# Dense operands on halves of the partitions, epsilon as a column of the product, and two roots in one GpSimd instruction

### What does this kernel compute?

```python
x = x + tanh(g_xattn[0]) * xattn0(layernorm(x), ctx)       # softmax attention + GELU MLP
x = x + tanh(g_ffn[0]) * ffn0(layernorm(x))                # three blocks: linear, layernorm, gelu, linear, residual
x = x + tanh(g_xattn[1]) * xattn1(layernorm(x), ctx)       # linear attention, below
x = x + tanh(g_ffn[1]) * experts(layernorm(x))             # 8 experts, top 2
...
# xattn1, 16 heads of 8 columns
qh = split(layernorm(q @ wq)); kh = split(layernorm(k @ wk)); vh = split(layernorm(v @ wv))
q_prime = relu(qh) + 1e-6
k_prime = (relu(kh) + 1e-6) * mask
kv = einsum('bhnd,bhne->bhde', k_prime, vh)
z = 1 / (einsum('bhnd,bhd->bhn', q_prime, k_prime.sum(-2)) + 1e-6)
att = einsum('bhnd,bhde,bhn->bhne', q_prime, kv, z)
att = att.reshape(bsz, -1, 128)       # heads and tokens mix: a row holds 16 tokens of one head
out = layernorm(att @ dense_w + dense_b)
```

### What was edited?

Dense layer: the operand AS holds half of the eight columns on the lower 64 partitions and the other half on the upper 64, for both sequences, so four tiles take the place of eight, and the dense product is done by four steps of two products with 64 tokens each, on either half of the output's partitions. The dense weights fit in one half-size load and one set of four centering products; the second set and its copy on ScalarE are gone. Both centered products of w1 move ahead of the dense product. Norm and attention products are repeated for the two halves. Epsilon: instead of a bias in the square, TensorE writes a further column into the sum, whose square is the epsilon; this adds a one-column product for y1, y2, q1 and the dense layer. The two powers of x2's variance (0.5 and -0.5) are one GpSimd instruction of two columns. The filling ahead of q1T is gone, the one ahead of x4 goes from 3 to 5 products.

```diff
+SUM_EPS = {"y1": FFN_EPS, "y2": FFN_EPS, "q1": FFN_EPS * LA_EPS, "dense": LA_EPS}
...
-IDLE = dict(x1=6, q1T_sb=1, x4=3, x4T=1)
+IDLE = dict(x1=6, x4=5, x4T=1)
...
-B_DW = (6, 0)
+B_DW = 6
...
-B_W1C = (1, 3)
+B_W1C = (0, 1)
 GATE0 = NCHUNK * 128
-RXW = 2 * D + 1
+RXW = 2 * D + 2
...
+            g.memset(rx[:, 2 * D:2 * D + 1], 0.0)
+            g.memset(rx[:, 2 * D + 1:RXW], 1.0 / D)
...
+            for i, eps in enumerate(SUM_EPS.values()):
+                g.memset(eps_col[:, i:i + 1], float(np.sqrt(eps * D)) / (D * EPS_K))
...
             v2 = variance("x2")
-            root("x2_std", v2, half).then_inc(M["ln_power"], 1)
-            pool.wait_ge(M["ln_power"], power("x2_std")[1])
+            i_std = POWERS.index("x2_std")
+            g.tensor_tensor(rstd[:, i_std:i_std + 2], v2.to_broadcast([TOK, 2]), half_pair[:], ALU.pow).then_inc(M["ln_power"], 2)
+            pool.wait_ge(M["ln_power"], power("x2")[1])
             g.tensor_tensor(scaled_eps[:], power("x2_std")[0], eps_y[:], ALU.mult).then_inc(M["scaled_eps"], 1)
-            root("x2", v2, neghalf).then_inc(M["ln_power"], 1)
             rstd_of("y0")
...
+            def eps_column(b, at, name):
+
+                i = list(SUM_EPS).index(name)
+                pe.matmul(ps[:, b, at:at + 1], epsmat[:], eps_col[:, i:i + 1], start=False, stop=False)
...
-            def dense_weights(hf):
+            def dense_weights():
 
                 for i in range(HALF):
-                    last = pe.matmul(ps[:, B_DW[hf], D * i:D * i + D], dense_wt[:, HALF * hf + i, :], center[:], start=True, stop=True)
+                    last = pe.matmul(ps[:, B_DW, D * i:D * i + D], dense_wt[:, i, :], center[:], start=True, stop=True)
                 last.then_inc(F["dense_w"], 1)
...
             centered_row(bank(B_Y[1]), m("fb")[:, 2:3])
+            eps_column(B_Y[1], D, "y1")
             pe.matmul(bank(B_Y[1]), hT[:, 0, :], fold[:, 1, :], start=False, stop=False)
...
             centered_row(bank(B_Y[2]), m("fb")[:, 4:5])
+            eps_column(B_Y[2], D, "y2")
             pe.matmul(bank(B_Y[2]), hT[:, 1, :], fold[:, 2, :], start=False, stop=False)
...
             queries(gT[:, 0, :], odd[:, 0, :], start=True)
+            eps_column(B_Q1, 2 * D, "q1")
...
+            def centered_w1(u):
+                pe.matmul(ps[:, B_W1C[u], 0:GATE0], center[:], ew1[:, 0, GATE0 * u:GATE0 * u + GATE0], start=True, stop=True).then_inc(F["w1c"], 1)
+
+            def kv_part(b, half_):
+
+                return kvx[:, b, 0:D].rearrange("p (h e) -> p h e", e=HD)[:, :, HALF * half_:HALF * half_ + HALF]
+
             pe.wait_ge(M["kvx_sb"], 1)
-            for b in range(NB):
-                pe.matmul(ps[S * b:S * b + S, B_NORM, 0:NH], epsmat[:], mean_cols[:], start=True, stop=False)
-            for b in range(NB):
-                pe.matmul(ps[S * b:S * b + S, B_NORM, 0:NH], epsmat[:], kvx[:, b, D:KVW], start=False, stop=False)
-            for b in range(NB):
-                pe.matmul(ps[S * b:S * b + S, B_ATT, 0:D], epsmat[:], kvx[:, b, 0:D], start=True, stop=False)
-            dense_weights(1)
+            pe.matmul(ps[:, B_NORM, 0:NB * NH], epsmat[:], mean_cols[:], start=True, stop=False)
+            pe.matmul(ps[:, B_NORM, 0:NB * NH], epsmat[:], kvx[:, :, D:KVW], start=False, stop=False)
+            for half_ in range(2):
+                pe.matmul(ps[S * half_:S * half_ + S, B_ATT, 0:NB * S], epsmat[:, 0:S],
+                          kvx[:, :, 0:D].rearrange("p b (h e) -> p b h e", e=HD)[:, :, :, HALF * half_:HALF * half_ + HALF], start=True, stop=False)
+            pe.wait_ge(ld_w1[0], 16)
+            centered_w1(0)
             pe.wait_ge(M["q1n"], 1)
             transpose(bank(B_T), YN[:]).then_inc(F["q1T"], 1)
             centered_row(bank(B_DENSE), m("dense_b"))
-            keep_clock(B_Y[1], "q1T_sb")
+            eps_column(B_DENSE, D, "dense")
             pe.wait_ge(M["q1T_sb"], 1)
-            for b in range(NB):
-                last = pe.matmul(ps[S * b:S * b + S, B_NORM, 0:NH], qT[:, S * b:S * b + S], kvx[:, b, D:KVW], start=False, stop=True)
+            for half_ in range(2):
+                for b in range(NB):
+                    last = pe.matmul(ps[S * half_:S * half_ + S, B_NORM, NH * b:NH * b + NH], qT[:, S * b:S * b + S], kvx[:, b, D:KVW],
+                                     start=False, stop=(b == NB - 1))
             last.then_inc(F["norm"], 1)
-            for b in range(NB):
-                last = pe.matmul(ps[S * b:S * b + S, B_ATT, 0:D], qT[:, S * b:S * b + S], kvx[:, b, 0:D], start=False, stop=True)
+            for half_ in range(2):
+                for b in range(NB):
+                    last = pe.matmul(ps[S * half_:S * half_ + S, B_ATT, S * b:S * b + S], qT[:, S * b:S * b + S], kv_part(b, half_),
+                                     start=False, stop=(b == NB - 1))
             last.then_inc(F["att"], 1)
 
-            def centered_w1(u):
-                pe.matmul(ps[:, B_W1C[u], 0:GATE0], center[:], ew1[:, 0, GATE0 * u:GATE0 * u + GATE0], start=True, stop=True).then_inc(F["w1c"], 1)
-
-            pe.wait_ge(ld_w1[0], 16)
-            centered_w1(0)
+            centered_w1(1)
             pe.wait_ge(M["dense_w_sb"], 1)
-            for e in range(HD):
-                pe.wait_ge(M["att_sb"], e + 1)
-                if e == HALF:
-                    pe.wait_ge(M["dense_w_sb"], 2)
-                last = pe.matmul(bank(B_DENSE), AS[:, e].rearrange("p b h n -> p (b h n)"), dense_w[:, e, :], start=False, stop=(e == HD - 1))
+            for i in range(HALF):
+                pe.wait_ge(M["att_sb"], i + 1)
+                for b in range(NB):
+                    last = pe.matmul(ps[S * b:S * b + S, B_DENSE, 0:D], AS[:, i, b], dense_w[:, i, :], start=False, stop=(i == HALF - 1))
             last.then_inc(F["dense"], 1)
-            centered_w1(1)
             keep_clock(B_R4, "x4")
...
-            def sum_squares(name, src, eps):
+            def sum_squares(name, src):
 
                 i = SUMSQ.index(name)
-                a.activation(square[:, 0:src.shape[1]], src, ACT.Square, scale=float(1 / np.sqrt(D)), bias=eps,
+                a.activation(square[:, 0:src.shape[1]], src, ACT.Square, scale=float(1 / np.sqrt(D)),
                              accum_out=sumsq[:, i:i + 1]).then_inc(M["ln_sumsq"], 1)
...
             act.wait_ge(F["q1T"], 1)
             a.activation(qT[:], bank(B_T), ACT.Relu, bias=l("lb"), scale=l("lg")).then_inc(M["q1T_sb"], 1)
-            act.wait_ge(F["dense_w"], 2)
-            a.copy(dense_w[:, HALF:HD, :].rearrange("p e d -> p (e d)"), ps[:, B_DW[1], :]).then_inc(M["dense_w_sb"], 1)
-            a.activation(dummy[:, 2:3], one[0:1], ACT.Silu)
             def w1_copy(u):
                 act.wait_ge(F["w1c"], u + 1)
                 a.copy(w1c[:, GATE0 * u:GATE0 * u + GATE0], ps[:, B_W1C[u], 0:GATE0]).then_inc(M["w1c_sb"], 1)
 
             w1_copy(0)
+            a.activation(dummy[:, 2:3], one[0:1], ACT.Silu)
+            w1_copy(1)
             act.wait_ge(F["dense"], 1)
-            sum_squares("dense", bank(B_DENSE), eps_dense[:])
-            w1_copy(1)
+            sum_squares("dense", bank(B_DENSE, D + 1))
...
-            v.tensor_copy(dense_w[:, 0:HALF, :].rearrange("p e d -> p (e d)"), ps[:, B_DW[0], :]).then_inc(M["dense_w_sb"], 1)
+            v.tensor_copy(dense_w[:].rearrange("p e d -> p (e d)"), ps[:, B_DW, :]).then_inc(M["dense_w_sb"], 1)
...
-            link(v.reciprocal(zz[:], bank(B_NORM, NH)))
-            v.tensor_tensor(slot_norm[:], l("token_slot").rearrange("p (b n) -> p b n", b=NB).unsqueeze(2).to_broadcast([TOK, NB, NH, NHI]),
-                            zz[:].unsqueeze(1).unsqueeze(3).to_broadcast([TOK, NB, NH, NHI]), ALU.mult).then_inc(M["slot_norm"], 1)
+            link(v.reciprocal(zz[:], bank(B_NORM, NB * NH)))
+            v.tensor_tensor(slot_norm[:], l("token_slot").unsqueeze(1).to_broadcast([128, NB * NH, NHI]),
+                            zz[:].unsqueeze(2).to_broadcast([128, NB * NH, NHI]), ALU.mult).then_inc(M["slot_norm"], 1)
             dve.wait_ge(M["slot_norm"], 1)
             dve.wait_ge(F["att"], 1)
-            for e in range(HD):
-                v.tensor_tensor(AS[:, e], bank(B_ATT).rearrange("p (h e) -> p e h", e=HD)[:, e].unsqueeze(1).unsqueeze(3).to_broadcast([TOK, NB, NH, NHI]),
+            for i in range(HALF):
+                v.tensor_tensor(AS[:, i].rearrange("p b (h n) -> p (b h) n", n=NHI),
+                                bank(B_ATT).rearrange("p (g i) -> p i g", i=HALF)[:, i].unsqueeze(2).to_broadcast([128, NB * NH, NHI]),
                                 slot_norm[:], ALU.mult).then_inc(M["att_sb"], 1)
```

(65 more changed lines are left out.)

### What did one profiled run look like?

One profiled execution on the slowest core, in us unless ns is written; L12 is line 12 of the kernel. 1 busy time (PEld: TensorE's weight loads), 2 busy tenths in 40 slices (PEclk: granted clock), 3 DMA queues, 4 the chain that ended last, 5 costly groups with the idle time before them and its releaser, 6 DMA issues.

```text
span 54.8 us, 1228 instructions; the slowest of 8 cores (53.9 to 54.8 us)
## 1 busy us (share of the span) xinstructions
PE 49.4 (90%) x427; PEld 39.3 (72%) x427; DVE 27.4 (50%) x99; ACT 21.4 (39%) x59; POOL 19.7 (36%) x68
## 2 busy tenths in 40 slices
PE   2998999998999979989799999789999999999920
PEld 0344758787897958665467487259999999999910
DVE  2032078388928369601315590644845557438630
ACT  4501130189562634555342983316612430430400
POOL 5747718987001783685012000440676000000000
PEclk9999999999999999999999999999999999999998
DMA  0489889999999999998200000000000000000001
GB/s 0 77 195 165 229 275 318 300 315 275 300 296 331 319 319 340 311 321 232 62 0 0 0 0 0 0 0 0 0 0 12 0 6 0 0 0 0 0 0 48
DMA packets 5638, 6.91 MB, mean 126 GB/s; under 512 B 672, under 2 KB 3872, under 8 KB 5632
## 3 DMA queue, kind: packets, MB, share of 16 engines
q1 hardware_dynamic: 5632, 6.84, 43.3%
HBM read 6.77 MB, written 0.07 MB: 125 GB/s over the span
## 4 chain that ended last, share of the span: by engine, by line
PE 69%; ACT 7%; DVE 6%; DMA 4%; POOL 4%; issue 3%; DVEq 0%; ACTq 0%; POOLq 0%
PE ps L690 16%; PE ps L705 10%; PE ps L399 5%; DMA X<-in_x 4%; POOL rstd L285 4%; PE ps L650 4%; PE ps L664 3%; ACT square L741 3%; PE ps L493 2%; PE ps L522 2%; PE ps L546 2%; PE ps L526 2%; PE ps L458 2%; ACT gT L750 2%; PE ps L551 2%
## 5 line engine op out<-in xcount | busy, mean ns | idle before, releaser
L690 PE MATMUL ps<-XT,ew 128*128 128x128 f32 x76 | 9.7, 276 | 0.0
L690 PEld LDWEIGHTS ps<-XT,ew 128*128 128x128 f32 x76 | 9.0, 192 | 0.0
L705 PE MATMUL ps<-ew,am 128*128 128x128 f32 (+1 forms) x48 | 6.7, 278 | 0.0
L285 POOL TENSOR_TENSOR rstd<-sumsq,neghalf 128x1 f32<-128x1 f32 x5 | 2.8, 553 | 9.9 <-ACT square L741 9.9
L705 PEld LDWEIGHTS ps<-ew,am 128*128 128x128 f32 (+1 forms) x48 | 6.0, 191 | 0.1
L409 PE MATMUL ps<-zeros 128*128 128x512 bf16 x11 | 4.3, 516 | 1.0 <-DVE zeros L852 1.0
L999 DVE TENSOR_TENSOR am<-ps,sg 128x384 f32<-128x384 f32 x4 | 2.2, 557 | 3.1 <-PE ps L690 2.9
L285 POOL TENSOR_TENSOR rstd<-mv,neghalf 128x1 f32<-128x1 f32 x5 | 2.8, 558 | 2.2 <-DVE mv L834 2.2
L850 DVE TENSOR_TENSOR YN<-ps,rstd 128x128 f32<-128x128 f32 x3 | 0.9, 292 | 4.5 <-POOL rstd L285 4.5
L409 PEld LDWEIGHTS ps<-zeros 128*128 128x128 bf16 x11 | 1.3, 125 | 2.6 <-issue 1.3
L990 DVE SCALAR_TENSOR_TENSOR X<-ps,wexp,X 128x128 f32<-128x128 f32 x8 | 2.8, 345 | 0.7 <-PE ps L705 0.3
(11 more groups left out here) (225 smaller groups left out, 109.4 us busy)
## 6 DMA issues: line engine op xcount, KB each, us to landing
ew<-in_w SPq DMA_DIRECT2D x4, 384.0 KB, 8.9
ew<-in_w SPq DMA_DIRECT2D x4, 320.0 KB, 7.9
ew<-in_w SPq DMA_DIRECT2D x8, 128.0 KB, 6.2
mlp<-in_mlp SPq DMA_DIRECT2D x1, 521.0 KB, 6.6
dense_wt<-in_dense SPq DMA_DIRECT2D x1, 512.0 KB, 8.7
qw<-in_qw SPq DMA_DIRECT2D x1, 384.0 KB, 5.0
ew<-in_w SPq DMA_DIRECT2D x8, 48.0 KB, 7.5
late<-in_late SPq DMA_DIRECT2D x1, 273.0 KB, 7.4
```

What stands on the lines that cost most here:

```text
L285: return g.tensor_tensor(power(name)[0], src, exponent[:], ALU.pow)
L690: last = pe.matmul(dst, ew1[:, e // 2, at:at + 128], XT[:], start=True, stop=True)
L705: last = pe.matmul(ps[:, B_OE + e % 2, 0:D], am[0:kn_, e % 2, j, :], ew2[0:kn_, e, j, :], start=(i == 0), stop=(i == NCHUNK - 1))
```

### How long did it take before?

| What | Value |
|---|---|
| time, median of 3 runs | 56.41 us (56.01 to 56.50) |
| the profiled execution: its time / its span | 56.51 us / 54.8 us |
| spans of the eight cores | 53.9 to 54.8 us |
| granted TensorE clock of the cores | 0.996 to 1.0 |
| busy: TensorE, VectorE, ScalarE, GpSimd | 90%, 50%, 39%, 36% |
| one MATMUL of L637, of L650 by itself, median | 288 ns, 275 ns |
| chain that ended last: TensorE, ScalarE, VectorE, GpSimd | 69%, 7%, 6%, 4% |

### What was expected?

One dependent chain through TensorE, ScalarE, GpSimd and VectorE was taken to set the end where the change acts: 56.41 - 0.9 (dense layer) + 0.2 (epsilon columns) = 55.7 us, range 55.1 to 56.4 us.

### What happened to the run time?

The edit saved 1.0% of the run time.

The changed kernel takes 55.88 us (median; 56.41 us before), a ratio of 0.9898 with a 95% interval of 0.988 to 0.9916: 0.53 us or 1.0% faster. The forecast was 55.7 us. Some executions of every kernel are slow, by one or more microseconds; times in this document are medians of all, ratios and their intervals leave the slow ones out.

What follows compares the result with a forecast made beforehand.

Steps and rivals of the forecast that it cites:

- TensorE sets the end in the dense product, and the halves overlap: Dense product, second layer: 16 instructions on alternating column halves, gaps of some 0.05 us instead of about 0.11 us each.
- 0.9 us gained by the dense layer: Dense layer: dense product ends at about 32.85 us against 33.75 us before, 0.9 us gained.
- The fourth AS tile ends 0.5 us before the product: Dense layer: VectorE's four AS tiles, 0.2 us apart from 31.45, end at 32.35 us; dense product at about 32.85 us.
- The epsilon columns cost 0.2 us, two of up to 0.22 us each, likely half: TensorE ahead of the odd products: two epsilon columns on the chain, up to 0.22 us each, likely half: +0.2 us.
- A second column of the root of x2 is free if it costs under 0.1 us: GpSimd root ahead of Y: Y waits for the copy of late2, so a second column under 0.1 us costs nothing.
- the earlier root of x2 would end no wait: GpSimd, merged root: the root of x2 comes earlier, but no wait ends by it; no gain.
- Sum: Whole kernel: 56.41 us less 0.9 for the dense layer plus 0.2 for the epsilon columns gives 55.7 us.
- The way to the other side: Dense product halves do not overlap, second root column costs 0.36 us: 56.9 us; slower by over 1% had chance 0.13.

### Why was the prediction right, and where it was off?

The main cause of the measured 0.53 us is the dense product: its 16 instructions took 2.02 us before and 1.09 us after, because products on the two halves of the array's columns run at once. On one half instructions start 0.109 us apart, hardly faster than at full width (0.112 us); two such rows side by side give the 0.055 us. With the same tiles and only the order changed, so that all products of one half come first, the group took 1.59 us and the kernel 0.9986 of the time before. The dense layer's part alone gave 0.9864 of the time before, the other two parts alone 1.0004. Where times are given after X below, X is the residual sum that starts the second layer, from which no load holds up the chain.

- *TensorE sets the end in the dense product, and the halves overlap.* Right. The prediction took a gap of 0.05 us from the four instructions of the attention products, which already stood on both halves; it was 0.055 us in the dense product. The Trainium skill (TensorEngine Tiling (Array Packing), Theoretical Speedup) gives up to 2x where a dimension is at most 64, as the 64 weight columns are here; the trace agrees, with 1.09 us in the place of 2.02 us.
- *0.9 us gained by the dense layer.* The mechanism was right, the size was off: 0.68 us. The group itself gained 0.93 us, but it started 0.24 us later (15.42 us after X with the dense layer alone, 15.18 us before), where 0.02 us had been put down. The prediction let the first AS tile slip by 0.16 us and counted that as covered by the second w1 product; it slipped by 0.24 us, and the dense product started as long after it as before (0.44 us). Four norm products in the place of two brought the reciprocal 0.14 us later, and the reciprocal of 32 columns took 0.36 us against 0.26 us for 16, which wasn't in the sum.
- *The fourth AS tile ends 0.5 us before the product.* Right in kind: the tiles took 0.88 us (0.9 us forecast) and the last was done at 32.71 us, the product at 33.36 us, 0.65 us later, so TensorE paced it. That there are only four of them matters all the same: eight tiles at the measured 0.2 us each would have ended at about 33.5 us (an estimate, 31.83 + 1.67 us), after the product.
- *The epsilon columns cost 0.2 us, two of up to 0.22 us each, likely half.* The sum was right by luck. The first column cost nothing, as it stood in a wait of TensorE, and the second the full 0.22 us. And the step left out what the change takes away: the bias of the squares. Each of the four squares took 0.09 us less. Three of these counted on the chain, 0.27 us, against 0.15 us that the columns delayed the square of y2, so this part gained 0.12 us net, and the step missed in sign. The Trainium skill (ScalarE: Activation LUTs, What ACT_TABLE_LOAD costs) says that a bias read from a column adds about 93 ns to an instruction; the trace agrees, 0.37 us with 128 columns and a bias, 0.28 us with 129 and none.
- *A second column of the root of x2 is free if it costs under 0.1 us, as Y, the first sum of the second layer, waits for another operand (the copy of late2 by ScalarE).* This step misread the wait, and its term of nothing was wrong. The 0.13 us between the end of the root and the start of Y, taken for slack, is there after the change too, when the root sets Y. The column cost 0.16 us and the instruction started 0.06 us later after the variance (why stays open), and Y came the whole 0.22 us later. With the two roots apart again Y started 1.69 us after X, as before. That the earlier root of x2 would end no wait was right: nothing on the chain came sooner for it.
- *Sum.* -0.9 + 0.2 + 0 = -0.7 us was forecast. The stages show -0.68 (dense) - 0.12 (epsilon) + 0.22 (root) = -0.58 us, and -0.59 us was read at the X of the third layer. The misses of the dense layer (0.22 us) and of the root (0.22 us) went one way and that of the epsilon part (0.32 us) the other, so that the time came close in part by luck.
- *The way to the other side*, no overlap and a root of two columns at 0.36 us more, came true in one of its two conditions: the second column did cost, though 0.16 us, and the overlap was there.

The clock played no part: the granted clock of the profiled execution was 0.994 to 1.0 on all cores after the change, although one filling was taken out.

### What carries over to other kernels?

Where a chain of small products sets the end, halves of 64 weight columns pay in full only if the program alternates between them at least every few instructions: the same work took 1.09 us alternating, 1.20 us in pairs of products and 1.59 us with one half behind the other, against 2.02 us at full width. Count what such a split adds ahead of it (repeated norm products, a reciprocal twice as wide: 0.24 us here), and when an operand is taken away, price the instruction that loses it: a bias column cost each square 0.09 us. Merging two instructions helps only if the first result isn't the one awaited: the merged root was 0.39 us shorter than two of 0.55 us, and still cost 0.22 us. And before a gap ahead of an instruction is called slack, compare it with the gap where that producer surely sets the start: here the 0.13 us between root and sum was there in both cases.

### What was not expected of the hardware?

- A product of one column with 128 weight columns held up a stream on TensorE for 0.22 us, as long as one of 128 columns. The chain shows 0.12 us for it and puts the other 0.11 us on the product behind it.
- TensorE starts instructions of the other half ahead of waiting ones: with two products per half and with four, the first instruction of the second half started before three instructions of the first half that stand ahead of it in the program (read from the spacing of the starts, on all cores).
- Four float32 instructions in a row on one half of the columns (two products) still overlap with the next four on the other half: three changes of half in 16 instructions took 1.20 us, only 0.11 us more than seven changes.
- On GpSimd the power of two columns took 0.71 us and of one 0.55 us, while a multiplication of one column took 0.19 us.
- VectorE's reciprocal took 0.26 us for 16 columns and 0.36 us for 32, so about 6 ns per further column (0.10 / 16).
